# Reading TensorE's banks one or two units behind their matmuls in a transformer layer with routed experts

**Profile.** One profiled execution on the slowest core, in us unless ns is written; L12 is line 12 of the kernel. 1 busy time (PEld: TensorE's weight loads), 2 busy tenths in 40 slices (PEclk: granted clock), 3 DMA queues, 4 the chain that ended last, 5 costly groups with the idle time before them and its releaser, 6 DMA issues.

```text
span 971.6 us, 18275 instructions
## 1 busy us (share of the span) xinstructions
PE 778.6 (80%) x5841; PEld 526.8 (54%) x5842; DVE 557.1 (57%) x1553; ACT 418.0 (43%) x821; POOL 386.6 (40%) x534
## 2 busy tenths in 40 slices
PE   3266997889889888888888899750699999999992
PEld 2043544445545544454454554440588888888882
DVE  5375664776776775776775765736244444444441
ACT  3024563455445454455454356340344444444440
POOL 4603332235235245236235337534134434444342
PEclk9597998979989998989898989775699999999997
DMA  4948538219319229419407824232244434444342
GB/s 114 166 63 158 67 70 150 44 49 204 56 45 213 49 60 182 66 35 183 68 34 153 185 95 149 63 111 87 49 72 77 71 63 79 74 67 75 63 68 28
DMA packets 88994, 90.04 MB, mean 93 GB/s; under 512 B 10817, under 2 KB 84546, under 8 KB 88930
## 3 DMA queue, kind: packets, MB, share of 16 engines
q1 hardware_dynamic: 75426, 71.16, 34.9%
q0 software_dynamic: 13504, 18.03, 11.5%
HBM read 52.78 MB, written 35.99 MB: 91 GB/s over the span
## 4 chain that ended last, share of the span: by engine, by line
PE 60%; DVE 17%; DMA 10%; SPq 4%; ACT 4%; issue 3%; POOL 1%; POOLq 0%; ACTq 0%
PE ps L686 11%; PE ps L704 10%; DMA k_stack<-parts_d 7%; PE ps L529 6%; PE ps L491 5%; DVE mx L989 5%; PE ps L514 4%; SPq L346 3%; PE ps L695 3%; PE ps L563 3%; PE ps L470 3%; PE ps L579 2%; PE ps L479 2%; DMA parts_d<-parts 2%; PE ps L678 2%
## 5 line engine op out<-in xcount | busy, mean ns | idle before, releaser
L782 ACT ACTIVATE probs<-ps 128x512 f32<-128x512 f32 x320 | 188.6, 596 | 207.8 <-PE ps L514 205.3
L989 DVE TENSOR_REDUCE mx<-ps 128x1 f32<-128x512 f32 (+3 forms) x352 | 219.7, 634 | 87.7 <-PE ps L493 86.4
L1359 POOL TENSOR_SCALAR_AFFINE_SELECT probs<-probs 128x256 f32<-128x256 f32 (+1 forms) x320 | 120.8, 387 | 278.6 <-ACT probs L782 277.3
L491 PE MATMUL ps<-k_stack,q_stack 96*128 96x256 bf16 (+3 forms) x512 | 150.5, 329 | 96.3 <-DVE mx L989 58.2
L1472 POOL DMA_INDIRECT out_rows<-y_sb,rows_sb x72 | 112.1, 1557 | 179.0 <-DMA out_rows<-y_sb,rows_sb 116.9
L491 PEld LDWEIGHTS ps<-k_stack,q_stack 96*128 96x128 bf16 x512 | 52.0, 103 | 162.6 <-DVE mx L989 98.6
L514 PE MATMUL ps<-q_stack,k_stack 99*128 99x512 bf16 (+3 forms) x512 | 132.7, 324 | 0.5 <-ACT probs L782 0.4
L529 PE MATMUL ps<-probs,v_aug 128*32 128x256 f32 (+1 forms) x1536 | 118.0, 384 | 0.9 <-ACT oT L786 0.8
L493 PE MATMUL ps<-mask_bf,ident_bf 128*128 128x128 bf16 x512 | 105.8, 231 | 0.0
L1270 DVE TENSOR_TENSOR eT_lo<-ps,eT_hi 128x256 fp32r<-128x256 f32 x72 | 30.6, 425 | 111.2 <-ACT eT_hi L875 111.2
L704 PE MATMUL ps<-w_hi,hT_hi 128*128 x288 | 86.4, 300 | 1.1 <-DVE hT_lo L1277 1.1
(11 more groups left out here) (155 smaller groups left out, 1419.6 us busy)
## 6 DMA issues: line engine op xcount, KB each, us to landing
parts_d<-parts SPq DMA_DIRECT2D x32, 384.0 KB, 2.5
q_stack<-parts_d SPq DMA_DIRECT2D x96, 128.0 KB, 4.4
k_stack<-parts_d SPq DMA_DIRECT2D x96, 128.0 KB, 7.6
rows_sb<-rows_d SPq DMA_DIRECT2D x72, 129.0 KB, 2.1
x_in<-in_L_attn_x SPq DMA_DIRECT2D x8, 512.0 KB, 9.1
x_res<-in_L_attn_x SPq DMA_DIRECT2D x8, 512.0 KB, 6.5
out_rows<-x_res SPq DMA_DIRECT2D x8, 512.0 KB, 6.5
q_stack<-in_L_ffn_w SPq DMA_DIRECT2D x4, 1024.0 KB, 6.4
```

What stands on the lines that cost most here:

```text
L491: pe.matmul(bank[:, c0:c0 + width], q_stack[0:SROWS, n % 2, h, i * P:(i + 1) * P], k_stack[0:SROWS, n % 2, h, 0:width], start=True, stop=F ...
L782: act.activation(probs[:, g % 2, u, :], ps[:, BANK_ST + u % 2, :], ACT.Exp, scale=SCALE).then_inc(exp_done, 1)
L989: dve.tensor_reduce(mx[:, i, h:h + per], bank.rearrange("p (h k) -> p h k", h=per), AX, ALU.max).then_inc(max_taken, 1)
L1359: pool.affine_select(out=view, in_=view, compare_op=ALU.is_ge, fill=0.0, base=0, pattern=pattern, channel_multiplier=-1).then_inc(masked, 1)
```

**Timings so far.**

- time, median of 3 runs: 976.39 us (970.18 to 981.35)
- profiled execution: time, span: 973.39 us, 971.6 us
- TensorE matmul busy: 778.6 us (80%), 5841 instructions
- VectorE busy: 557.1 us (57%), 1553
- ScalarE busy: 418.0 us (43%), 821
- GpSimd busy: 386.6 us (40%), 534
- chain that ended last: PE 60%, DVE 17%, DMA 10%, SP's queue 4%, ACT 4%, issue 3%

**Task.**

```python
def reference(x, w_qkv, b_qkv, w_proj, b_proj, w_router, w1, w2):
    q, k, v = split(layernorm(x) @ w_qkv + b_qkv, 3)         # to [b, 16 heads, 512, 16]
    s = where(causal, einsum('bhqd,bhkd->bhqk', q, k) / 4, -inf)
    x = x + merge_heads(softmax(s) @ v) @ w_proj + b_proj
    t = layernorm(x)
    vals, idx = top_k(t @ w_router.T, 2)
    gates = softmax(vals)
    h = gelu(einsum('td,edf->etf', t, w1))
    y = einsum('etf,efd->etd', h, w2)
    return x + sum_over_2(gates * y[idx])
```

**Patch.**

- Instructions that read a bank (ScalarE's high parts, VectorE's rests, copies and normalisations) stand one or two units behind the matmuls that fill it, where many stood in the same unit.
- The projections `QK2`, `QK3`, `V0`, `V1`, the transposes of `x` and `QK0`, `QK1` of the batch after next stand earlier. The transposes and output projection of the batch behind stand later in their stage, the router's transposes and matmuls a stage later, and the routing on VectorE, the ranks and the placing move into the next iteration's first stage; the pipeline has one more iteration at its end.
- The output bias is cut into three bf16 rows once, and a matmul of ones with the three rows opens each of the 32 accumulations of the output projection. GpSimd's addition of the bias to the residual input is gone.
- The copy of the payload `pay` is made by ScalarE in place of GpSimd.
- Splitting the maxima into bf16 parts is spread over units. The last two splits of the experts' low parts stand around the added iteration.

The core of the diff, cut; `...` marks what is left out.

```diff
-    for b in range(-1, B + 1):
-        core, post, nxt, ahead = flags(b)
+    for b in range(-1, B + 2):
+        core, post, nxt, ahead, late = flags(b)
         if post:
             yield "A2", b - 1
         if nxt:
             yield "QK2", b + 1
             yield "QK3", b + 1
+        if late:
+            yield "K", b - 2
+        if nxt:
+            yield "V0", b + 1
         if post:
             yield "A3", b - 1
             yield "J0", b - 1
             yield "J1", b - 1
-        if nxt:
-            yield "V0", b + 1
         if core:
             yield "A0", b
         if nxt:
             yield "V1", b + 1
-        if post:
-            yield "R", b - 1
         if ahead:
             yield "X0", b + 2
             yield "X1", b + 2
+            yield "QK0", b + 2
         if core:
             yield "A1", b
         if ahead:
-            yield "QK0", b + 2
+            yield "QK1", b + 2
         if post:
-            yield "K", b - 1
-        if ahead:
-            yield "QK1", b + 2
+            yield "R", b - 1
...
 def ma_order():
     for b in range(-1, B + 1):
-        core, post, nxt, ahead = flags(b)
+        core, post, nxt, ahead, late = flags(b)
         if core:
             yield "M1", b
         if post:
             yield "T0", b - 1
             yield "T1", b - 1
+        if nxt:
+            yield "M0", b + 1
+        if post:
             yield "Y0", b - 1
             yield "Y1", b - 1
-        if nxt:
-            yield "M0", b + 1
 def flags(b):
-    return 0 <= b < B, b >= 1, b + 1 < B, b + 2 < B
+    return 0 <= b < B, 1 <= b <= B, b + 1 < B, b + 2 < B, 2 <= b <= B + 1
...
+            sp.wait_ge(bias_cut, NPART + 1)
+            for part in range(NPART):
+                sp.dma_start(bproj_rows[part:part + 1, :], bproj_cut[:, part, :]).then_inc(bias_laid, 16)
...
                 mv_free(f"J{u}", n)
+                if n == 0 and u == 0:
+                    pe.wait_ge(bias_laid, 16 * NPART)
                 for t in (2 * u, 2 * u + 1):
+                    o = mv(f"J{u}", n)[:, (t % 2) * D:(t % 2 + 1) * D]
+                    pe.matmul(o, ones_bf[0:NPART, :], bproj_rows[:, :], start=True, stop=False)
                     for k in range(KD):
-                        mm = pe.matmul(mv(f"J{u}", n)[:, (t % 2) * D:(t % 2 + 1) * D], attnT[:, k, t * P:(t + 1) * P],
-                                       wproj[:, k, :], start=(k == 0), stop=(k == KD - 1))
+                        mm = pe.matmul(o, attnT[:, k, t * P:(t + 1) * P], wproj[:, k, :], start=False, stop=(k == KD - 1))
...
-                n = b + 1
+                core, post, nxt, ahead, late = flags(b)
+                n, m = b + 1, b + 2
                 for u in range(S_UNITS):
                     mixed(u, maxima=(b, 3) if core else None, scores=(b, 0) if core else None,
                           values=(b - 1, 3) if post else None)
                     if post and u == 1:
                         o_transposes(b - 1, 2)
-                    if nxt and u == 3:
+                    if nxt and u == 2:
                         qk(n, 2)
-                    if nxt and u == 6:
+                    if nxt and u == 4:
                         qk(n, 3)
+                    if late and u == 7:
+                        ranks(b - 2)
+                    if nxt and u == 8:
+                        v(n, 0)
                 if nxt:
                     pe.wait_ge(half_loaded[n % 2][0], 16 * 12 * (n // 2 + 1))
@@ -610,57 +626,55 @@
                           values=(b, 0) if core else None)
                     if post and u == 1:
                         o_transposes(b - 1, 3)
-                    if core and u == 2:
+                    if core and u == 3:
                         max_transposes(b, 1)
-                    if post and u == 4:
+                    if post and u == 5:
                         attn_transposes(b - 1, 0)
-                    if post and u == 5:
+                    if post and u == 7:
                         attn_transposes(b - 1, 1)
-                    if post and u == 7:
+                    if post and u == 9:
                         project(b - 1, 0)
-                    if post and u == 8:
+                    if post and u == 10:
                         project(b - 1, 1)
-                    if nxt and u == 9:
-                        v(n, 0)
                 for u in range(S_UNITS):
                     mixed(u, maxima=(n, 1) if nxt else None, scores=(b, 2) if core else None,
                           values=(b, 1) if core else None)
                     if core and u == 1:
                         o_transposes(b, 0)
-                    if nxt and u == 3:
+                    if nxt and u == 2:
                         v(n, 1)
-                    if post and u == 8:
-                        y_transposes(b - 1, 0)
-                    if post and u == 9:
-                        y_transposes(b - 1, 1)
-                    if post and u == 10:
-                        router(b - 1)
+                    if ahead and u == 5:
+                        x_transposes(m, 0)
+                    if ahead and u == 6:
+                        x_transposes(m, 1)
+                    if ahead and u == 9:
+                        qk(m, 0)
                 if nxt:
                     pe.wait_ge(half_loaded[n % 2][1], 16 * 12 * (n // 2 + 1))
                 for u in range(S_UNITS):
                     mixed(u, maxima=(n, 2) if nxt else None, scores=(b, 3) if core else None,
                           values=(b, 2) if core else None)
-                    if ahead and u < KD:
-                        x_transposes(b + 2, u)
-                    if nxt and u == 2:
+                    if nxt and u == 3:
                         max_transposes(n, 0)
-                    if core and u == 3:
+                    if core and u == 1:
                         o_transposes(b, 1)
-                    if ahead and u == 5:
-                        qk(b + 2, 0)
+                    if ahead and u == 2:
+                        qk(m, 1)
+                    if post and u == 5:
+                        y_transposes(b - 1, 0)
                     if post and u == 7:
-                        ranks(b - 1)
-                    if ahead and u == 8:
-                        qk(b + 2, 1)
+                        y_transposes(b - 1, 1)
+                    if post and u == 10:
+                        router(b - 1)
...
+            def pay_copy(n):
+                act.wait_ge(ln2_applied, NT * (n + 1))
+                act.wait_ge(scattered, 16 * (2 * NT * n + 1))
+                act.copy(pay[:, 1, :, 0:D], pay[:, 0, :, 0:D]).then_inc(pay_copied, 1)
...
+                core, post, nxt, ahead, late = flags(b)
+                n, m = b + 1, b + 2
                 for u in range(S_UNITS):
                     if core:
                         exps(b, 0, u)
-                    if nxt and u == 3:
+                    if nxt and u == 2:
                         qk_high(n, 2)
-                    if nxt and u == 4:
+                    if late and u == 4:
+                        act.wait_ge(route_step, ROUTE_STEPS * (b - 2) + 14)
+                        act.activation(gate[:, 1, :], gate[:, 0, :], ACT.Exp).then_inc(gate_exp, 1)
+                    if nxt and u == 5:
                         mid_part(n, 2)
-                    if nxt and u == 6:
                         qk_high(n, 3)
                     if nxt and u == 7:
                         mid_part(n, 3)
@@ -814,10 +835,10 @@
                 for u in range(S_UNITS):
                     if core:
                         exps(b, 1, u)
-                    if core and u == 2:
+                    if core and u == 4:
                         max_copy(b, 1)
-                    if post and u in (4, 5):
-                        ma_copy(b - 1, f"T{u - 4}", attnT[:, u - 4, :])
+                    if post and u in (6, 8):
+                        ma_copy(b - 1, f"T{(u - 6) // 2}", attnT[:, (u - 6) // 2, :])
                 if core:
                     o_copy(b, 0)
@@ -826,39 +847,39 @@
                 for u in range(S_UNITS):
                     if core:
                         exps(b, 2, u)
-                    if ahead and u == 6:
-                        apply_norm(b + 2, b % 2)
-                    if post and u in (8, 9):
-                        ma_copy(b - 1, f"Y{u - 8}", yT[:, u - 8, :])
+                    if ahead and u < NT:
+                        apply_norm(m, u)
+                    if ahead and u in (5, 7):
+                        x_high(m, (u - 5) // 2)
                 if core:
                     o_copy(b, 1)
-                if b == B:
-                    split_high(3)
+                if ahead:
+                    qk_high(m, 0)
                 for u in range(S_UNITS):
                     if core:
                         exps(b, 3, u)
-                    if ahead and u < KD:
-                        x_high(b + 2, u)
```

(207 more changed lines are left out.)

15 lines of the change are left out of this document (9 added, 6 removed).

**Predicted.** The prediction took TensorE to bound the kernel between 100 and 580 us, with waits for VectorE's maxima and for stacks. Its sum was 976.4 - 24 - 6 - 4 + 5 + 1 = 948 us, range 928 to 967 us.

**Outcome.** The edit saved 8.5% of the run time.

| | before | after |
|---|---|---|
| time, median | 973.28 us (965.01 to 981.35, 4 runs) | 887.37 us (887.11 to 889.6, 4 runs) |
| profiled execution: time, span | 973.39, 971.6 us | 887.44, 885.7 us |
| score loop (first to last start of a score matmul for the maxima) | 41.5 to 587.3, 545.8 us | 41.9 to 506.3, 464.4 us |
| behind the loop (last transposed scores, routing, experts) | 384.3 us | 379.4 us |
| TensorE busy, whole span | 778.6 us | 755.6 us |

The ratio is 0.9148, 95% interval 0.9079 to 0.9217. Of the 85.9 us between the two spans, 81.4 lie in the score loop.

A forecast was written before the change was run, and what follows sets the result against it.

The forecast's parts named there:

- 4 us at the end of attention: Behind the last batch's placing: half of two low-part subtractions, 8.80 us together, moves into VectorE's wait for the router, 4 us less.
- 6 us of new work: Added cost: about 5 us for 32 three-row bias matmuls on TensorE, about 1 us for cutting the bias before the first batch.
- Reading one or two units later hides the handover, 24 us: 100 to 580 us: later bank readings hide the ScalarE-VectorE handover; about half of 48.1 us waits for maxima goes, 24 us.
- 6 of the 12.7 us for stacks come back: 100 to 580 us: projections placed earlier let stacks be stored earlier, returning 6 of 12.7 us of TensorE's waits.
- GpSimd's bias add is off the path: GpSimd's bias add and payload copy were taken as off the path, so removing them got no gain.
- Spreading the second norm and the routing: No loop gain counted; the opposing case had routing's steps in a stage's first six units delaying maxima, ending at 990 us.
- The bias matmuls cost 5 us: On TensorE: 32 added three-row bf16 matmuls, overlapped, charged about 0.15 us each, 5 us.

**Why the forecast was wrong: the right direction, a third of the size.**

The forecast was 948 us, 28 us less than before, from 24 us for reading banks later, 6 us for earlier stacks and 4 us at the end of attention, less 6 us of new work. The kernel came to 887.4 us, some 86 us less. Its main steps failed. The largest gain was put down to the later readings, which gave nothing by themselves. The earlier projections were given 6 us, for stacks alone, though they do more. TensorE's busy time was put 5 us up, and fell by 27.1 us in the loop. In the stretch that the forecast was made from (100 to 580 us before, 100 to 506 us after), waits for maxima fell from 48.1 to 10.2 us (24 us forecast) and waits for stacks from 12.7 to 1.1 us (6 us forecast); the waits ahead of it fell too, so that over the whole loop they went from 58.2 to 14.0 and from 37.1 to 20.0 us.

**The main cause is that the projections and the transposes of `x` stand earlier on TensorE.** Put back in the changed kernel, they cost 47.1 us of the 86. Moved into the kernel before, together with the first norm's steps that must go ahead of them and a spread splitting of the maxima, they took it to 0.9645 of its time (935.2 us). The traces show two ways. The stacks of queries and keys return sooner: put back, TensorE's waits for stacks are 55.1 us in place of 20.0. And `QK0` and the transposes fill a stretch in which VectorE is full: moved into the kernel before, the waits for maxima fell from 58.2 to 38.2 us; put back, they rose from 14.0 to 20.4 us. Put back, TensorE's busy time in the loop also rose by 12.0 us, with 74.5 us at half rate in place of 31.0. How the 47 us divide between the two ways was not tried, nor was the spread splitting of the maxima alone.

- **"Reading one or two units later hides the handover, 24 us": failed.** In the kernel before, with VectorE's readings moved a unit later (and ScalarE's middle parts and GpSimd's low parts that follow them), waits for maxima fell by 19.4 us, but a later reading also delays the stacks, whose waits rose by 18.2 us, and the time stayed (ratio 0.999, interval 0.9943 to 1.0036). With the projections earlier it pays: added to the kernel before it then gives 15 us, and without it the changed kernel is 16 us slower. The forecast took the wait that it saw for the price, and did not ask what else hangs on the same reading.
- **"6 of the 12.7 us for stacks come back": under-sized, and this step holds the main cause.** 11.6 us of the 12.7 went. Against the changed kernel with the old places of the projections, whose readings are late, the earlier places take 35.1 us off the waits for stacks. The step counted stacks alone; that the same matmuls would fill a stretch in which TensorE stopped for VectorE had no term.
- **The clock was left out.** At half rate TensorE spent 78.5 us of the loop from 112 us on before and 6.8 us after, and its busy time in the loop fell from 459.9 to 432.8 us with 13 matmuls more. The digits of PEclk in the page before showed the dips. Most falls came behind bunched stops: no TensorE work at all from 149.18 to 152.59 us, then a clock of 0.50; 1.73 and 1.70 us of work in two stretches of 3.4 us, then 0.57. They did not follow the sum of waits: with 64 short delays put on VectorE the maxima cost 36.0 us in waits of at most 1.6 us, and half-rate time from 112 us on stayed at 6.8 us. Bunched stops as the cause are read from the traces and were not tried by themselves, and the two falls that are left in the changed kernel have no stop ahead of them. The Trainium skill, page "TensorE: Matmul & The Clock Gate", section "HAM oscillation — how this bites in real kernels", says that waits for data between short bursts of matmuls throttle the array anew each time; the wait for stacks of 4.9 us ahead of 152.59 us agrees.
- **"GpSimd's bias add is off the path": wrong.** With bias add and payload copy back on GpSimd the kernel took 896.4 us, 9.0 more, though 32 matmuls were gone. During the 2.36 us add, a VectorE operation on 4 elements per partition took 1.95 us, where its group takes 169 ns without it, and the maxima stood behind. The kernel before has such an operation in six batches (1.94 to 2.27 us), and the clock falls within 6 us of the start of each; with bias add and copy back in the changed kernel, half-rate time from 112 us on rose from 6.8 to 20.5 us. The Trainium skill, page "SBUF — State Buffer", section "Who interferes with whom", states that a VectorE instruction with two SBUF inputs contends with a GpSimd instruction that reads SBUF; both are of that kind, and the trace agrees. The bias add's and the copy's shares of the 9.0 us were not tried apart.
- **Spreading the second norm and the routing was given no gain of its own in the loop; with the rest of the chain behind it is worth 13 us there.** With that chain put back (output projection, second norm, router and routing at their old places) the kernel took 905.9 us, 18.5 more. 13.1 us of that lie in the loop, 5.0 behind it.
- **"4 us at the end of attention": right.** Behind the last score matmul for the maxima the time fell from 384.3 to 379.4 us. The low-part splits that stand behind the last placing halved, as forecast, from 8.80 to 4.39 us; the other half ran at 566.82 us, ahead of the last routing (chain of waits of the kernel after):

```profile
578.30 0.28 DVE slot_f L1110 x2
578.93 4.39 DVE w_lo L1128 x2
```

- **"The bias matmuls cost 5 us": about right.** TensorE's busy time is 755.6 us with them and 751.5 us with bias and payload copy back on GpSimd: 4.1 us, a rough figure, as the clock differs too (20.5 us at half rate without them against 6.8).

Undone one at a time from the changed kernel, the parts are worth 47.1 (projections), 18.5 (chain behind), 15.8 (lag) and 9.0 us (bias and payload), 90.4 together where the change brought about 86: nearly additive, though the lag is worth nothing on its own, and these parts leave out the spread splitting of the maxima. By the ratios (0.9623, 0.9339, 0.9333 and 0.9253 against 0.9148, of 970 us) they are 46, 19, 18 and 10 us: the order holds for the first and the last, while the middle two are equal.

**What to carry to other kernels.**

When engines run fixed lists, ask of every stretch in which one of them is full what independent work the other could do there, and place matmuls that feed a long round trip as early as their inputs allow; it brought more here than shortening the handover that the waits pointed at. Before delaying a reading, look up what is stored or sent from it. Where the page shows dips of the clock in a stretch with waits, add to the sum what busy time would be without them, as an estimate.

**What was not expected of the hardware.**

- With 64 short delays on VectorE, waits for maxima of 36.0 us in 66 pieces of at most 1.6 us left the granted clock from 112 us on at 0.99. In the kernel before, 58.2 us in 70 pieces of at most 2.0 us, several in a row, together with 37.1 us of waits for stacks, came with 0.92.
- A GpSimd add of 128x1024 held a VectorE operation of 128x4 for 1.95 us, more than ten times its usual 0.17 us.
- Added waits raised TensorE's busy time by 7.0 us with no more half-rate time from 112 us on. 6.1 us of half-rate time more lay before 112 us, which can make some 3 us of it (an estimate: half), so a change of busy time is not all clock.
- In the changed kernel the clock fell at 373.3 and at 496.2 us though TensorE was busy for the whole 3.40 us ahead.
